# A grouped 1x1 convolution with residual and GELU: tiles 0 to 2 stored in pieces through ScalarE's queue, all else in one queue

## The diff under test

SBUF holds 13 tiles. SyncE's queue takes loads 0 to 12, then loads 13 to 15 as tiles 0 to 2 are stored, then stores 3 to 15. ScalarE stores each chunk of tiles 0 to 2 right behind its GELU, in its own queue, as a piece of 128 rows of 1024 columns (4 KB); in DRAM these pieces are contiguous, in an output that the host puts together. The other stores keep rows of 16 KB. The space that the program reserves for DMA descriptors in SBUF is set to 2048 bytes per partition.

```diff
--- before.py
+++ after.py
@@ -17,29 +17,32 @@
 
 WIDE = 4096
 TILES = COLUMNS // WIDE
-SLOTS = 12
+SLOTS = 13
 
 
 
-
-EMPTIED = 8
+EARLY = TILES - SLOTS
 
 BANK = 512
 CHUNK = 2 * BANK
 CHUNKS = WIDE // CHUNK
 PSUM_SLOTS = 4
 DMA = 16
+DGE_SCRATCH = 2048
 
 
 def build_program():
-    nc = bass.Bass("TRN2", target_bir_lowering=False)
+    nc = bass.Bass("TRN2", target_bir_lowering=False, dynamic_dma_scratch_size=DGE_SCRATCH)
     fp32 = mybir.dt.float32
     GELU = mybir.ActivationFunctionType.Gelu
     ADD = mybir.AluOpType.add
 
     x = nc.dram_tensor("x", [TILES, C, WIDE], fp32, kind="ExternalInput").ap()
     wc = nc.dram_tensor("wc", [C, C], fp32, kind="ExternalInput").ap()
-    out = nc.dram_tensor("out", [TILES, C, WIDE], fp32, kind="ExternalOutput").ap()
+    out = nc.dram_tensor("out", [C * COLUMNS], fp32, kind="ExternalOutput").ap()
+    split = C * EARLY * WIDE
+    out_pieces = out[:split].rearrange("(t k c n) -> t k c n", t=EARLY, k=CHUNKS, c=C)
+    out_tiles = out[split:].rearrange("(t c n) -> t c n", t=TILES - EARLY, c=C)
 
     with ExitStack() as ctx:
         weights = ctx.enter_context(nc.sbuf_tensor("weights", [C, C], fp32))
@@ -68,16 +71,18 @@
 
             def store(t):
                 sp.wait_ge(gelu_ready, (t + 1) * CHUNKS)
-                sp.dma_start(out[t], slots[:, t % SLOTS, :]).then_inc(tile_stored[t], DMA)
+                sp.dma_start(out_tiles[t - EARLY], slots[:, t % SLOTS, :]).then_inc(tile_stored[t], DMA)
 
             for t in range(SLOTS):
                 load(t)
-            for t in range(EMPTIED):
+            for t in range(SLOTS, TILES):
+                sp.wait_ge(tile_stored[t - SLOTS], CHUNKS * DMA)
+                load(t)
+            for t in range(EARLY, TILES):
                 store(t)
-            sp.wait_ge(tile_loaded[TILES - 2], DMA)
-            for t in range(EMPTIED, TILES):
-                store(t)
-            for t in range(TILES):
+            for t in range(EARLY):
+                sp.wait_ge(tile_stored[t], CHUNKS * DMA)
+            for t in range(EARLY, TILES):
                 sp.wait_ge(tile_stored[t], DMA)
 
         @block.tensor
@@ -109,16 +114,14 @@
         def _(act):
             act.dma_start(weights[:, :], wc).then_inc(weights_loaded, DMA)
             for t in range(TILES):
-                if t == SLOTS:
-                    act.wait_ge(tile_stored[EMPTIED - 2], DMA)
-                    for u in range(SLOTS, TILES):
-                        act.wait_ge(tile_stored[u - SLOTS], DMA)
-                        act.dma_start(slots[:, u % SLOTS, :], x[u]).then_inc(tile_loaded[u], DMA)
                 for k in range(CHUNKS):
                     n = t * CHUNKS + k
                     act.wait_ge(sum_ready, n + 1)
                     nc.scalar.activation(cells(t, k * CHUNK, CHUNK), cells(t, k * CHUNK, CHUNK),
                                          GELU).then_inc(gelu_ready, 1)
+                    if t < EARLY:
+                        act.wait_ge(gelu_ready, n + 1)
+                        act.dma_start(out_pieces[t, k], cells(t, k * CHUNK, CHUNK)).then_inc(tile_stored[t], DMA)
 
     return nc
 
@@ -140,6 +143,9 @@
 
     out = np.empty(parts.shape, dtype=x.dtype)
     for core, result in enumerate(results):
-        columns = result["out"].reshape(TILES, C, WIDE).transpose(1, 0, 2).reshape(C, IMAGES, PIXELS)
+        split = C * EARLY * WIDE
+        early = result["out"][:split].reshape(EARLY * CHUNKS, C, CHUNK).transpose(1, 0, 2).reshape(C, EARLY * WIDE)
+        late = result["out"][split:].reshape(TILES - EARLY, C, WIDE).transpose(1, 0, 2).reshape(C, -1)
+        columns = np.concatenate([early, late], axis=1).reshape(C, IMAGES, PIXELS)
         out[core // GROUPS, :, core % GROUPS] = columns.transpose(1, 0, 2)
     return out.reshape(x.shape)
```

## The program it belongs to

```python
def reference(x, wc):            # x: (8, 512, 128, 128) f32, wc: (4, 128, 128) f32
    xr = transpose(x, (0, 2, 3, 1)).reshape(B, H, W, 4, 128)
    out = einsum('bhwij,ijk->bhwik', xr, wc)
    out = out.reshape(B, H, W, C).transpose(0, 3, 1, 2)
    return gelu(x + out, approximate=False)
```

## The kernel as it stood

| | |
|---|---|
| median of 3 runs | 205.96 us (205.3 to 206.06) |
| profiled execution | 204.69 us |
| its span, slowest core | 202.9 us (all cores 201.4 to 202.9) |
| moved per core | 67.23 MB, mean 331 GB/s |
| busy TensorE, VectorE, ScalarE | 67%, 39%, 34% of the span |
| mean granted TensorE clock, cores | 0.752 to 0.755 |

### Profiler output for the unedited kernel

The page is one execution under the profiler, slowest core; times in us unless marked ns, Lnnn a source line. Parts: engine busy times, 40 slices in busy tenths (PEclk is TensorE's granted clock), DMA queues, the critical chain, the costliest instruction groups (busy, mean ns, idle before and its releaser), DMA issues.

```text
span 202.9 us, 968 instructions; the slowest of 8 cores (201.4 to 202.9 us)
## 1 busy us (share of the span) xinstructions
PE 136.1 (67%) x256; PEld 57.2 (28%) x256; DVE 78.4 (39%) x64; ACT 68.8 (34%) x65; POOL 0.2 (0%) x4
## 2 busy tenths in 40 slices
PE   0069999999999999999999200019999997000000
PEld 0024444444444444444444000004444442000000
DVE  0006665656556465565656300002655656000000
ACT  0006645455454544545455400001455454200000
POOL 0000000000000000000000000000000000000000
PEclk9999988888888888888888755556888888555555
DMA  5999999999999999999999994999999999999993
GB/s 185 312 317 313 362 339 326 339 339 346 352 371 317 338 357 417 400 355 349 358 355 352 355 333 145 271 291 287 339 329 426 339 358 358 362 339 346 362 349 161
DMA packets 4756, 67.23 MB, mean 331 GB/s; under 512 B 528, under 2 KB 656, under 8 KB 656
## 3 DMA queue, kind: packets, MB, share of 16 engines
q1 hardware_dynamic: 4032, 58.72, 82.3%
q10 hardware_dynamic: 720, 8.45, 13.6%
HBM read 33.62 MB, written 33.55 MB: 331 GB/s over the span
## 4 chain that ended last, share of the span: by engine, by line
PE 67%; DMA 11%; another core or an unknown queue 4%; DVE 1%; ACT 1%; issue 0%; ACTq 0%; DVEq 0%
PE products L93 67%; DMA slots<-x 6%; DMA weights<-wc 5%; DVE slots L105 1%; ACT slots L120 1%; DVEq L104 0%; ACTq L119 0%; ACTq L115 0%; ACTq L113 0%
## 5 line engine op out<-in xcount | busy, mean ns | idle before, releaser
L93 PE MATMUL products<-slots,weights 128*128 128x512 f32 x256 | 136.1, 704 | 35.2 <-DMA slots<-x 23.4
L105 DVE TENSOR_TENSOR slots<-products,slots 128x1024 f32<-128x1024 f32 x64 | 78.4, 1225 | 94.2 <-PE products L93 94.2
L120 ACT ACTIVATE slots<-slots 128x1024 f32<-128x1024 f32 x64 | 67.5, 1057 | 87.9 <-DVE slots L105 87.9
L93 PEld LDWEIGHTS products<-slots,weights 128*128 128x128 f32 x256 | 57.2, 225 | 113.0 <-issue 113.0
L120 ACT ACT_TABLE_LOAD x1 | 1.3, 1283 | 17.0 <-DVE slots L105 17.0
L35 POOL MEMSET const-bfloat16-1.0<- 128x1 bf16 x1 | 0.1, 102 | 0.0
L35 POOL MEMSET const-uint8-127<- 128x1 uint8 x1 | 0.1, 101 | 0.0
L35 POOL MEMSET const-float32-0.0<- 128x1 f32 x1 | 0.1, 99 | 0.5 <-issue 0.5
L35 POOL MEMSET const-float32-1.0<- 128x1 f32 x1 | 0.1, 98 | 0.0
## 6 DMA issues: line engine op xcount, KB each, us to landing
out<-slots SPq DMA_DIRECT2D x16, 2048.0 KB, 41.2
slots<-x SPq DMA_DIRECT2D x12, 2048.0 KB, 43.5
slots<-x ACTq DMA_DIRECT2D x4, 2048.0 KB, 21.6
weights<-wc ACTq DMA_DIRECT2D x1, 64.0 KB, 10.5
```

What stands on the lines that cost most here:

```text
L93: last = nc.tensor.matmul(products[:, n % PSUM_SLOTS, bank:bank + BANK], weights[:, :], cells(t, k * CHUNK + bank, BANK), start=True, stop ...
L105: nc.vector.tensor_tensor(cells(t, k * CHUNK, CHUNK), products[:, n % PSUM_SLOTS, :], cells(t, k * CHUNK, CHUNK), ADD).then_inc(sum_ready, 1)
L120: nc.scalar.activation(cells(t, k * CHUNK, CHUNK), cells(t, k * CHUNK, CHUNK), GELU).then_inc(gelu_ready, 1)
```

## Measured

The kernel now needs 2.5% more time.

The changed kernel takes 210.94 us (median of 4 runs, 210.74 to 211.26) against 205.89 us for the kernel before (median of 4): 1.0252 times the time, 95% interval 1.0227 to 1.0277. The forecast was 202.7 us.

The account below looks back on a forecast made before the run. DMA traffic, 67.23 MB per core with 16 engines nearly always full, was taken as the bound. From 205.96 us: -3.8 for the turn, +1 hole, +0.5 packets, about -1 mixing gave 202.7 us, range 198.5 to 208.

Parts of the forecast that it names:

- the turn from stores back to loads goes: Between 118 and 130 us nothing computes and DMA runs at 233 GB/s; removing this was to save 3.8 us.
- stores among the loads: Early stores leaving beside the loads: no loss expected from mixing reads and writes, rather a gain of about 1 us.
- last load held back: Load 15 is released about when the queue runs dry; 1 us allowed for a small hole there.
- short packets: Early stores use 1536 packets of 4 KB in place of 384 of 16 KB; 0.5 us allowed.
- The estimate of a piece: Each 128-row piece in ACT's queue beside the loads takes 7 to 10 us, 12 pieces some 85 to 115 us.
- the last load is released when the queue runs dry: Loads and early stores, 19 tiles, take about 118 us at 340 GB/s; the last load is released about then.
- the same formula: Time lost in the 118 to 130 us window: 12 x (340 - 233) / 340 = 3.8 us.
- The way to the slow side: Each short packet costs 0.1 us extra, 9.6 us per engine, and last pieces delay load 15: about 210 us; slower 0.23.
- TensorE off the path: TensorE finishes 16 tiles near 147 us, long before the last store is due, so its time doesn't count.

## Review

### Why the prediction was wrong

The main cause of the slowdown, 210.94 us in place of 205.89, is that tiles are stored while others are loaded. It costs in two ways: loads with stores among them move at a lower rate, and the last load, which had to wait for the third of these tiles to be stored, left the DMA engines short of work near 120 us (the hole).

Every kernel that stored during the loads was slower than the one before: the changed one at 1.025 of its time, with whole tiles of 16 KB rows in place of the pieces 1.008, with the pieces in SyncE's own queue 1.013, with two later stores put ahead of the held-back load 1.019. Two kernels without such stores were not slower. With 12 short-row pieces in ScalarE's queue at the moments of the changed kernel, but as loads, the time was 0.999, and with all loads ahead of all stores 0.994. (Both leave out the first three output tiles: the bytes are moved, at the end, but are other data.) From 20 to 96 us the eight cores moved 327 to 333 GB/s with the pieces as stores and 335 to 341 with the pieces as loads. Turning the direction of 6.3 MB, with the wait that hangs on those stores, is worth 2.6% or 5.4 us.

The runs also say how the 5 us divide, since two of the kernels that store during the loads have no held-back load. Each figure is a difference of two ratios with 0.2 to 0.4 points of uncertainty in each.

| step of the sum | forecast | by the run with long rows | by the run in one queue |
|---|---|---|---|
| the turn from stores back to loads goes | -3.8 us | -1.3 | -0.2 |
| stores among the loads | -1 | +3.0 | +2.9 |
| last load held back | +1 | +3.5 | +2.5 |
| short packets | +0.5 | none seen | none seen |

The first column of measurements goes from all loads first (0.994) to long rows (1.008) to the changed kernel (1.025), the second from the pieces as loads (0.999) to the pieces in SyncE's queue (1.013) to the changed kernel.

1. **"The change removes the turn, -3.8 us, but for a small hole of 1 us": failed.** A hole stayed and was no smaller: from 118 to 130 us the slowest core moved 188 GB/s, before it was 233. The early stores trickled out for 100 us, the last landed at 121.0 us, when load 14 had been in for 0.1 us. Load 15 was issued behind it, and all 13 stores behind that. The estimate of a piece (7 to 10 us) was right, with tile 2 stored 101 us after the start at 20 us, 8.4 us a piece, and so was the statement that the last load is released when the queue runs dry. What was mis-sized is the price of that. A load that is issued only when the queue is empty does not land 6 us after the one before, as loads do in a full queue, but 10.7 to 11.0 us after it on the four slow cores and 7.7 to 8.8 on the others. The forecast had a row for it: the first of the four late loads of the kernel before took 11.95 us.

2. **The hole of the kernel before was overpriced too.** It was read on one core. The other seven moved 281 to 336 GB/s in the window where this one moved 233, and the core with 336, for which the same formula gives 0.1 us in place of 3.8, ended at 202.6 us, against 202.9. A mean rate over 16 DMA engines also counts as lost what is a wait of early engines for late ones. The engines' shares of store 7 ended between 121.9 and 129.2 us; the next load was in by 136.1, 6.9 us after the slowest, hardly more than the 6 us from one load to the next in a full queue. With neither hole nor mixing the kernel gained 0.6% (1.3 us): it ran without a gap to 195 us, and on its slowest core the last 9 us had a DMA share of 0.22, with engines up to 11 us apart. The kernel before has such an end too, only less of it: from 195 to 203 us its eight cores have shares of 0.29 to 0.65, those of the run with all loads first 0.20 to 0.42.

3. **"No loss from mixing, rather 1 us of gain": wrong in sign, and 4 us off.** The forecast took 417 and 400 GB/s, where stores follow loads, as the rate of mixed traffic. They are the gain of a single turn from loads to stores. The run with all loads first has it just once, 406 GB/s over 10 us, between 340 ahead of it and 352 behind. The way back from stores to loads costs: in the run with the pieces in SyncE's own queue slices of 255 to 278 GB/s alternate with 358 to 374, and the mean is 321. Only the half of the cycle that gains was read.

4. **The price of short packets was right.** The forecast allowed 0.5 us. With the first three tiles stored in short rows in the old order the kernel took 0.997 of the time before. The way to the slow side that the forecast named, about 210 us, came close to the measured 210.94 us by luck: its price of 0.1 us a short packet, which no row gave, is refuted, and only its second half, the last pieces holding back load 15, did happen. "DMA: Bandwidth & Descriptors" of the Trainium skill (Queues, rings and completion order) says that each DMA engine takes turns between the queues it has work for, packet by packet. The traces agree that the queues share by turns whose size goes with the rows: rows of 16 KB in the second queue had tile 2 stored at 67.3 us, rows of 4 KB at 121.0, when a piece of 0.52 MB took 8.4 us, 62 of some 323 GB/s. Whether a turn is one row they don't show.

5. **TensorE off the path: right.** It ended at 147.5 us (forecast 147), with a granted clock of 0.81 for most of its work. In the run with all loads first it was done at 124.5 us, with 112.5 us busy against 135.1 and a granted clock of 1.00 up to 118 us, and that moved the end by nothing that can be seen.

With two later stores put ahead of the held-back load, the idle time went and the kernel won back only 0.6%: that filling brought two more turns. It is not shown what in the memory or the DMA engines makes loads with stores among them slower than either alone; the runs show only that it is neither the second queue nor the short rows.

### What to carry to other kernels

Where a kernel is bound by its transfers, keep loads and stores in long runs of one direction: in all four kernels here that slipped stores in among the loads, this cost more than the idle time that it was meant to fill, though the stores were only a sixth of the traffic of that stretch. Don't let anything on which the main queue waits leave through a slow side stream; here that was some half of the loss. And before a gap in the mean rate is booked as a gain, read it on all cores, and look at when the first and the last DMA engine finish: where early engines only wait for late ones, closing the gap gave back at most a third of what its mean rate promised (1.3 of 3.8 us).

### What was not expected of the hardware

- The 16 DMA engines of a core drift apart when nothing stops them: 2.2 us between first and last at the first load, 11.0 us at store 15 of the slowest core of the run with all loads first. The stop of core 1 in the kernel before set it back from 7.3 to 2.3 us; on core 0, which hardly stopped, it went from 5.4 only to 4.0.
- A turn from loads to stores moved 404 to 432 GB/s over 5 to 10 us, above the 335 to 341 of loads and the 349 to 355 of stores. "HBM Reference" of the Trainium skill (Specifications (TRN2)) gives about 358 GB/s to each core of a pair. With all eight cores at work, the long stretches of stores agree with that, the loads stay some 5% below it, and the turns stand above it.
- In the changed kernel's profiled execution, one core of each two neighbours (0, 2, 5, 7) ended at 204.5 to 205.1 us and the other (1, 3, 4, 6) at 207.9 to 209.0, while before all lay between 201.4 and 202.9. From 118 to 130 us the first four moved 287 to 294 GB/s and the others 183 to 193. It is no trait of these cores: in another execution of the same kernel 0, 3, 5 and 7 were the slow ones. That the core which comes out of the hole first takes bandwidth from its neighbour fits this; it was not tested.
